# Eleven entries of an order table changed in a fused attention and scan kernel

### What does this kernel compute?

```python
x = x + _L0_conv_ref(_gn(x), ...)   # q, k, v = split(dwconv3x3(conv1x1(x))); softmax(l2norm(q) @ l2norm(k).T * temperature) ...
x = x + _L1_conv_ref(_gn(x), ...)
...
def step(carry, kv_t):              # of _L1_conv_ref, for every pixel, in both directions
    p, q, o = carry
    kt, vt = kv_t
    no = jnp.maximum(o, u + kt)
    A = jnp.exp(o - no)
    Bw = jnp.exp(u + kt - no)
    y = (A * p + Bw * vt) / (A * q + Bw)
    no2 = jnp.maximum(w + o, kt)
    A2 = jnp.exp(w + o - no2)
    B2 = jnp.exp(kt - no2)
    return ((A2 * p + B2 * vt, A2 * q + B2, no2), y)
...
h = jax.nn.sigmoid(r) * x_bi        # then a layer norm over channels, and Wo
```

### What was edited?

Eleven entries of the tables get another slot. The first pair starts at slot 10, and with it its projections of keys and values move, which stand at -3 and 0 from the pair's start. The difference stands in the slot of the maximum, the scan of p in that of the weights, the logarithm of the denominator one slot later and the reciprocal deviation (`rstd`) one slot earlier. The logits come in the slot of the norms, the second half of the depthwise taps two slots later; one pair of statistics, one load, one split and the aggregation of the statistics move by one or two slots. No instruction is added or removed, and the order of the pairs stays.

```diff
-TAP_SLOT = [9, 24]
+TAP_SLOT = [9, 26]
...
-BESIDE = {'pairs': [9, 18, 24, 30, 36, 44, 51, 60], 'max': 0, 'diff': 1, 'exp': 2, 'scan': 4, 'weigh': 5, 'sums': 6, 'den': 5, 'num': 6, 'y': 8, 'r': 8, 'sigmoid': 9, 'gate': 11, 'centre': 12, 'square': 12, 'var': 13, 'rstd': 14, 'norm': 15, 'wo': 16, 'last': 17}
+BESIDE = {'pairs': [10, 18, 24, 30, 36, 44, 51, 60], 'max': 0, 'diff': 0, 'exp': 2, 'scan': 4, 'weigh': 5, 'sums': 5, 'den': 6, 'num': 6, 'y': 8, 'r': 8, 'sigmoid': 9, 'gate': 11, 'centre': 12, 'square': 12, 'var': 13, 'rstd': 13, 'norm': 15, 'wo': 16, 'last': 17}
...
-ATT = {'norms': 34, 'logits': 36, 'softmax': 36, 'factors': 37, 'taps': 37, 'matrices': 38, 'largest': 39, 'split': 40}
+ATT = {'norms': 34, 'logits': 34, 'softmax': 36, 'factors': 37, 'taps': 37, 'matrices': 38, 'largest': 39, 'split': 40}
...
-GN1 = {'stats': 21, 'mean': 24, 'spread': 25, 'var': 26, 'scale': 27}
+GN1 = {'stats': 22, 'mean': 24, 'spread': 25, 'var': 26, 'scale': 27}
...
-STATS_SLOT = [3, 4, 12, 17]
-LOAD_SLOT = [0, 1, 5, 8, 15, 19, 48, 51]
+STATS_SLOT = [3, 4, 12, 16]
+LOAD_SLOT = [0, 1, 5, 10, 15, 19, 48, 51]
...
-SPLIT_SLOT = [45, 48, 51, 55]
+SPLIT_SLOT = [45, 48, 51, 56]
```

More of the change, by code:

```diff
@@ L116, in final @@
     return times is ALONE and j == PAIRS - 1
-ATT = {'norms': 34, 'logits': 36, 'softmax': 36, 'factors': 37, 'taps': 37, 'matrices': 38, 'largest': 39, 'split': 40}
+ATT = {'norms': 34, 'logits': 34, 'softmax': 36, 'factors': 37, 'taps': 37, 'matrices': 38, 'largest': 39, 'split': 40}
 KV_AT = [-3, 0]
-GN2 = dict(stats=0, mean=1, spread=2, var=3, scale=4, bias=5, copied=6, r=20)
-GN1 = {'stats': 21, 'mean': 24, 'spread': 25, 'var': 26, 'scale': 27}
+GN2 = {'stats': 0, 'mean': 1, 'spread': 2, 'var': 3, 'scale': 4, 'bias': 5, 'copied': 6, 'r': 20}
+GN1 = {'stats': 22, 'mean': 24, 'spread': 25, 'var': 26, 'scale': 27}
 STREAM = 2
-STATS_SLOT = [3, 4, 12, 17]
-LOAD_SLOT = [0, 1, 5, 8, 15, 19, 48, 51]
+STATS_SLOT = [3, 4, 12, 16]
+LOAD_SLOT = [0, 1, 5, 10, 15, 19, 48, 51]
 KEEP_SLOT = 22
-SPLIT_SLOT = [45, 48, 51, 55]
+SPLIT_SLOT = [45, 48, 51, 56]
 ORDER = [c for j in range(HALF) for c in (j, NCH - 1 - j)]
```

### What does the profiler show before the change?

How to read it: one execution, slowest core, us unless ns; L and a number is a source line. 1 busy time by engine, 2 the same in 40 slices (tenths; PEclk the granted TensorE clock), 3 DMA queues, 4 the chain that set the end, 5 groups by cost and what they waited for, 6 DMA issues and landing times. The chain is left out here.

```text
span 1815.4 us, 26498 instructions
## 1 busy us (share of the span) xinstructions
PE 1540.2 (85%) x9898; PEld 1015.8 (56%) x9898; DVE 1512.4 (83%) x2085; ACT 1006.9 (55%) x1221; POOL 38.1 (2%) x36
## 2 busy tenths in 40 slices
PE   3999998899899998989979998999989898977145
PEld 3966874477545674467744775467744676432011
DVE  4634688987999788987999889998889869898996
ACT  2222465656466554756556654665547565457565
POOL 3200000000000000000000000000000000000000
PEclk9999998999889999999999999999989999986566
DMA  4213111222022021221112120220212120100001
GB/s 114 77 35 99 29 43 42 66 61 71 10 64 78 19 71 32 63 67 46 43 40 76 45 71 20 64 76 10 71 36 59 30 62 10 34 18 0 18 0 35
DMA packets 41075, 86.51 MB, mean 48 GB/s; under 512 B 11856, under 2 KB 18800, under 8 KB 38640
## 3 DMA queue, kind: packets, MB, share of 16 engines
q1 hardware_dynamic: 40944, 84.77, 17.0%
HBM read 36.22 MB, written 12.58 MB: 27 GB/s over the span
## 5 line engine op out<-in xcount | busy, mean ns | idle before, releaser
L666 PE MATMUL banks<-wq_a,x_a 128*128 128x192 f16 (+1 forms) x2376 | 430.4, 252 | 29.9 <-DMA x_c<-low 13.8
L666 PE MATMUL banks<-wq_b,x_b 128*128 128x192 f16 (+1 forms) x2376 | 430.1, 251 | 0.0
L924 ACT ACTIVATE qkT<-banks,pix_mask 128x192 f32<-128x192 f32 (+1 forms) x264 | 109.5, 416 | 365.7 <-PE banks L666 353.4
L666 PEld LDWEIGHTS banks<-wq_a,x_a 128*128 128x128 f16 (+1 forms) x2376 | 240.9, 101 | 64.4 <-issue 53.8
L666 PEld LDWEIGHTS banks<-wq_b,x_b 128*128 128x128 f16 (+1 forms) x2376 | 239.1, 101 | 35.0 <-issue 34.0
L1382 DVE TENSOR_TENSOR_SCAN q_run<-ax,q_run,bx 96x512 f32<-96x512 f32 x120 | 147.4, 1268 | 96.5 <-ACT ax L1032 91.9
L666 PE MATMUL banks<-v_a,a_a 128*96 128x512 f16 x576 | 224.6, 390 | 0.5 <-DMA a_c<-a_a 0.3
L666 PE MATMUL banks<-v_b,a_b 128*96 128x512 f16 x576 | 223.6, 388 | 0.0
L1421 DVE TENSOR_TENSOR_SCAN o_run<-cols,o_run,kv 96x512 f32<-96x512 f32 x128 | 157.2, 1268 | 2.3
L666 PE MATMUL banks<-x_a,wq_a 128*96 128x512 f16 x360 | 148.5, 412 | 9.1 <-DVE low L1302 8.9
L658 PE MATMUL banks<-xs,kvr_scaled 96*96 96x512 f32 x256 | 134.8, 656 | 17.8 <-ACT gate L1007 15.6
(11 more groups left out here) (192 smaller groups left out, 2629.2 us busy)
## 6 DMA issues: line engine op xcount, KB each, us to landing
xst<-x SPq DMA_DIRECT2D x56, 384.0 KB, 3.6
xs<-x SPq DMA_DIRECT2D x15, 768.0 KB, 7.4
x_b<-x_a SPq DMA_DIRECT2D x32, 195.0 KB, 2.5
x_c<-low SPq DMA_DIRECT2D x96, 65.0 KB, 2.1
out<-xs SPq DMA_DIRECT2D x8, 768.0 KB, 4.3
out<-xs SPq DMA_DIRECT2D x14, 384.0 KB, 3.6
v_b<-v_a SPq DMA_DIRECT2D x16, 195.0 KB, 2.5
v_c<-low SPq DMA_DIRECT2D x48, 65.0 KB, 2.0
```

Source lines behind the costliest of these rows:

```text
L666: mm = pe.matmul(dst, stationary, moving, start=(i == 0), stop=(i == n - 1))
L924: act.activation(qkT[0:m, i % QRING, :], QBANK[RING_BANK["q", i]][0:m, 0:QK], ACT.Copy, scale=pix_mask[0:m, i:i + 1]).then_inc(qk_evac, 1)
```

### How fast was the old version?

| | before |
|---|---|
| time, median of 3 (lowest to highest) | 1812.8 us (1809.97 to 1815.19) |
| profiled execution, time / span | 1817.33 us / 1815.4 us |
| TensorE (PE) busy | 1540.2 us, 85% |
| VectorE (DVE) busy | 1512.4 us, 83% |
| ScalarE (ACT) busy | 1006.9 us, 55% |
| PE / DVE busy in 730 to 930 us | 177.68 / 174.46 us of 200 |
| PE / DVE busy in 1130 to 1330 us | 184.79 / 175.90 us of 200 |

### What was predicted before the run?

The prediction took TensorE, then VectorE from slot 24, to bound the kernel; one 1.6 us gain an image, counted once for two neighbouring waits, times six gave about 10 us off: 1803 us, between 1785 and 1820.

### Did it help?

Run time went down by 1.2%.

| | before | after |
|---|---|---|
| time, median (lowest to highest) | 1813.01 us (1809.97 to 1815.19) | 1791.54 us (1789.99 to 1792.81) |
| profiled execution, time / span | 1817.33 / 1815.4 us | 1792.81 / 1790.7 us |

The ratio is 0.9882, 95% interval 0.9865 to 0.9900: 21.5 us faster. It was forecast faster, and the time lies in the range that was given, but the gain is twice the 10 us that were summed up.

What follows compares the result with a forecast made beforehand.

Steps and rivals of the forecast that it cites:

- The two engines in turn bind it: Per image of 60 slots: TensorE nearly gapless in the first third, VectorE full from slot 24; only waits change.
- The shared banks: First pair's value projection, slot 9 to 10: saves TensorE 2.6 us; key projection adds 1.0 us; gain 1.6 us an image.
- The layer norm's wait filled by the scan of p: Ending pairs: VectorE's 2.8 us an image for reciprocal deviations mostly fills; with the neighbouring gain counted once, 1.6 us.
- The earlier differences help only ScalarE where VectorE is full: Differences made earlier: relief for ScalarE only, since VectorE is full from slot 24; no gain counted.
- nothing counted for the attention: TensorE's softmax wait, 3.8 us an image: logits wait for norms instead and scan of p precedes softmax, so no gain.
- The 77.4 us for exponentials: VectorE's wait for the exponentials that ScalarE makes at TensorE's pace: stays at 77.4 us.
- The stall at slot 34: Strongest way to slower: logits' new 2.6 us wait for norms, old 3.8 us kept; about 1819 us; slower 0.21.

### Why the time fell, and why twice as far as forecast

**The main cause.** In slots 36 to 40 VectorE and ScalarE waited for each other. The kernel before made the difference of the pair that starts in slot 36 behind two products of the attention matrices; ScalarE's exponentials waited 9.27 us for it, the copy of a chunk of v that TensorE had ended 8.0 us earlier stood behind them in ScalarE's queue, and VectorE in turn waited 2.06 us for that copy. The change puts the difference ahead of the products and, by moving the scan of p ahead of the softmax, takes 2.45 us out of the same stretch. With these two entries alone on the kernel before it took 1799.0 us against 1813.4, a ratio of 0.9922 (0.9905 to 0.9938), which is about two thirds of the 21.5 us.

Neither gives anything by itself: the scan of p alone measured 1.0016 of the time before, and the difference with the logarithm of the denominator and the reciprocal deviation, without the scan, 1.0022. (The difference quite alone was not run.) The scan alone leaves the difference where it was in time, so the 2.06 us stay; the difference without the scan lies 1.3 us in the way of the products, for which TensorE then stood 3.66 us instead of 1.17. In the kernel after with the difference put back, VectorE waits 1.9 us a period for the copy again, and the ratio is 0.9950 instead of 0.9882.

VectorE's waits in these slots show it for every kernel that ran: for the copy of v (L1302), and for TensorE's products of the attention matrices (L1269, L1276), in us from 330 to 1530 us.

| what was changed | copy of v | products | sum | time against before |
|---|---|---|---|---|
| nothing | 7.2 | 5.8 | 13.0 | 1 |
| first pair | 3.4 | 9.5 | 12.9 | 1.0002 |
| taps | 0.4 | 12.7 | 13.1 | 1.0002 |
| logits | 7.6 | 4.7 | 12.3 | 1.0036 |
| scan of p | 9.9 | 2.6 | 12.5 | 1.0016 |
| difference, logarithm of the denominator, reciprocal deviation | 0 | 15.6 | 15.6 | 1.0022 |
| everything but the difference | 9.5 | 2.9 | 12.4 | 0.9950 |
| difference and scan of p | 0 | 3.5 | 3.5 | 0.9922 |
| these two, logarithm of the denominator, reciprocal deviation | 0 | 3.5 | 3.5 | 0.9916 |
| everything | 0 | 3.5 | 3.5 | 0.9882 |

Wherever one of the two entries is missing, the two waits trade against each other and their sum stays above 12 us; with both it is 3.5 us. Over six whole periods the two entries alone take 11.2 us off this sum, of the 14.0 us by which they shorten the six; the whole change takes 8.2 us off it, of 18.5.

A higher TensorE clock is not what gave these 14 us: the granted clock was 0.919 to 0.925 in the executions with the two entries alone, and 0.921 to 0.929 in those of the kernel before on the same chip.

**The two engines in turn bind it: in keeping with what was measured.** VectorE has the same work, and the period shortened by 3.1 us while its gaps shrank by 3.3 us. TensorE's gaps stayed at 20.0 us a period, and the same matmuls took 2.9 us less. No run tests this step by itself.

**The shared banks, 1.6 us an image: wrong.** The first pair's later start was to save TensorE 2.6 us at the gate for 1.0 us at the keys. It did, in the waits: 2.6 us fell to 0.5, and 1.2 us came at the receptance, whose product waits for the copy of the keys. But with the first pair alone moved, TensorE waited 18.6 us in 1200 us for the copies of q and k instead of 3.6, and the time was 1.0002 of that before. The step that failed is that a wait taken away counts as time: this one came back, 2.5 us an image, at other copies that ScalarE makes. Why those came later was not followed up.

**The layer norm's wait filled by the scan of p: right, and worth nothing there.** The 16.9 us in six images went, and the output addition two slots later waited 22.7 us instead of 2.1: in one period that was read, TensorE ended the projection it needs 93.9 us behind the start of the split of the attention matrix, against 94.5 us before.

**"The earlier differences help only ScalarE where VectorE is full", and nothing counted for the attention: the steps that failed and hid the gain.** VectorE was taken as full from slot 24 on. It was not: it waited there for the copy of v, 7.2 us in 1200 us, and that wait led over ScalarE's queue back to the difference. The scan of p was seen as a delay of the softmax; it is at the same time a delay taken out from behind it, and that is what paid for the difference. What was counted as nothing gave 14 us, and the 1.6 us an image that were counted gave nothing when their entry ran alone. So it is luck that the time fell into the range.

**"The 77.4 us for exponentials stay": wrong.** They fell to 67.8 us. With the difference and the scan of p alone they were still 74.9 us, so most of this belongs to other entries; the first pair's later start alone brought them to 66.9 us, but with no gain in time.

**The stall at slot 34: it came, and larger.** Priced at 2.6 us an image as the way to a slower time, it was 4.7 us in the kernel after, and the logits alone cost 6.6 us (1.0036). In the whole change it did not decide: VectorE's own wait for the norms' product came to 4.0 us in 1200 us, and its wait for the softmax's exponentials, 4.1 us before, went. That TensorE's standing there costs only what VectorE then waits is a reading, not shown by a run of its own.

**What is left open.** About 7 us, the step from 0.9922 to 0.9882, belong to the other entries together. The first pair, the taps and the logits gave 0, 0 and a loss alone, so these need each other or the rest as well; which pairs of them do was not tried, nor were the statistics, load and split slots by themselves. In this step VectorE's wait for the exponentials fell by 7.1 us, and the granted clock of the profiled executions rose from 0.921 to 0.930; neither is shown to be its cause.

### What carries over to other kernels?

In a table of slots a wait has to be followed over every queue that it passes through, here from VectorE to ScalarE's copy, to the exponentials ahead of it and back to VectorE, until an instruction is found that could stand earlier. Two moves can each cost a little and together give 14 us, so a move that fails alone is tried again with the one that pays for its price. A wait that vanishes is a gain only if the next one on the same engine doesn't grow by as much; compare the whole list, not one line.

### What did the runs show of the hardware?

TensorE's product for the attention matrices took 1.69 us in the kernel before and 3.19 us in the kernel that had the difference, the logarithm of the denominator and the reciprocal deviation moved but not the scan of p. There TensorE had stood 3.66 us ahead of it. In the kernel before it had worked from 914.62 to 920.81 us and then stood 1.17 us. The stretch that holds the product in that kernel, and then the same of the kernel before (us, busy time of PE, PEld, DVE, ACT, POOL, granted clock, DMA share, GB/s):

```profile
931.50:934.80 3.30, 3.25 (x5) 1.36 (x6) 1.74 (x3) 3.27 (x4) 0.00 (x0) 0.50 0.25 70
```

```profile
921.90:924.00 2.10, 2.02 (x7) 0.99 (x8) 2.10 (x4) 0.31 (x1) 0.00 (x0) 1.00 0.13 35
```

The granted clock is 0.50, the lower of its two levels (1.2 GHz), and 1.00 (2.4 GHz) in the kernel before. So a stall there was paid twice, once as idle time and once as 1.5 us of a slower product. The Trainium skill, "TensorE: Matmul & The Clock Gate", Part 1: The HAM clock gate, says that the throttled state is the default and that activity releases it; these two rows agree with that.

ScalarE's copy of v began 8.0 us after TensorE had ended the chunk, behind exponentials that waited for VectorE. The same section of the Trainium skill says that ScalarE's and VectorE's queues are strictly first in, first out; the trace agrees.
